# Audio tower on one core: the first mixture's shared first layer on the array's four quarters, with a new order of steps

**Profile.** How to read it: one execution, slowest core, us unless ns; L and a number is a source line. 1 busy time by engine, 2 the same in 40 slices (tenths; PEclk the granted TensorE clock), 3 DMA queues, 4 the chain that set the end, 5 groups by cost and what they waited for, 6 DMA issues and landing times.

```text
span 1845.1 us, 40736 instructions
## 1 busy us (share of the span) xinstructions
PE 1750.1 (95%) x13216; PEld 897.1 (49%) x13216; DVE 1235.2 (67%) x3335; ACT 1013.9 (55%) x1956; POOL 415.5 (23%) x431
## 2 busy tenths in 40 slices
PE   4678899999999999999999999999999999999886
PEld 2234445555555455555554555555555555544431
DVE  3235667777777777777777777777777777776652
ACT  2134465565555655656566566665665666555542
POOL 1001112222122222221222222212222222122221
PEclk8659899999999999999999999999999999999997
DMA  2000221212222212122221222222212122222222
GB/s 95 6 17 17 60 51 35 63 39 61 62 62 62 45 41 56 43 62 62 62 62 39 46 51 48 62 62 62 60 36 51 46 53 62 57 58 57 58 46 51
DMA packets 82247, 95.46 MB, mean 52 GB/s; under 512 B 23952, under 2 KB 81680, under 8 KB 82064
## 3 DMA queue, kind: packets, MB, share of 16 engines
q1 hardware_dynamic: 82192, 94.76, 22.5%
HBM read 89.70 MB, written 5.03 MB: 51 GB/s over the span
## 4 chain that ended last, share of the span: by engine, by line
PE 80%; issue 13%; POOL 3%; DVE 2%; ACT 2%; POOLq 1%; DMA 0%; DVEq 0%; SPq 0%; ACTq 0%
PE p_in L709 10%; PE p_out L724 9%; PE p_bc L546 6%; PE p_conv L485 6%; PE p_bc L553 6%; PE p_win L662 6%; PE p_bc L536 3%; PE p_win L680 3%; PE p_bc L595 3%; PE p_win L670 3%; PE p_bc L561 3%; PE p_bc L635 3%; PE p_bc L618 3%; PE p_conv L502 1%; PE p_win L663 1%
## 5 line engine op out<-in xcount | busy, mean ns | idle before, releaser
L938 ACT ACTIVATE hid_e<-p_in 128x936 f32<-128x936 f32 x256 | 242.8, 948 | 99.1 <-PE p_in L709 88.8
L709 PE MATMUL p_in<-scaled,plain 64*128 64x468 f32 x1024 | 268.1, 586 | 9.2 <-ACT hid_e L938 4.2
L724 PE MATMUL p_out<-hid_e,plain 128*64 128x468 f32 x1024 | 252.5, 573 | 0.0
L1060 DVE TENSOR_TENSOR omega<-p_bc,plain 117x936 f32<-117x936 f32 x128 | 144.9, 1132 | 124.2 <-PE p_bc L546 120.9
L1216 POOL TENSOR_TENSOR rstdF<-varF,minus_half 117x4 f32<-117x4 f32 x32 | 32.9, 1027 | 856.2 <-DVE varF L1043 856.2
L1168 DVE TENSOR_TENSOR scaled<-featsE,w_allE 128x468 f32<-128x468 f32 x256 | 173.7, 689 | 15.9 <-issue 6.0
L1147 DVE TENSOR_REDUCE neg_max<-p_win 128x8 f32<-128x512 f32 x128 | 88.1, 688 | 95.6 <-PE p_win L663 95.3
L553 PE MATMUL p_bc<-omega,normedB 117*64 117x468 f32 x512 | 132.9, 598 | 13.5 <-DVE omega L1060 13.5
L546 PE MATMUL p_bc<-queries,featsB 64*117 64x468 f32 x512 | 138.3, 616 | 7.8 <-ACT zed L837 6.3
L1222 POOL TENSOR_TENSOR k_head<-k_win,plain 128x512 f32<-128x512 f32 x128 | 132.2, 1061 | 55.3 <-ACT k_win L901 55.3
L662 PE MATMUL p_win<-k_head,q_bd 128*128 128x512 f32 x256 | 139.3, 626 | 0.0
(11 more groups left out here) (207 smaller groups left out, 3279.4 us busy)
## 6 DMA issues: line engine op xcount, KB each, us to landing
w_allE<-w_dramE SPq DMA_DIRECT2D x128, 468.0 KB, 6.2
w_allC<-w_dramC SPq DMA_DIRECT2D x128, 117.0 KB
x_in<-x_dram SPq DMA_DIRECT2D x32, 250.0 KB
out_dram<-y_out SPq DMA_DIRECT2D x32, 117.0 KB
plain<-plain_dram SPq DMA_DIRECT2D x1, 2175.0 KB, 11.7
w_dramE<-w_rowsE SPq DMA_DIRECT2D x32, 29.2 KB, 1.8
w_biasE<-w_dramE SPq DMA_DIRECT2D x32, 29.2 KB, 6.0
h_all<-last_dram SPq DMA_DIRECT2D x1, 520.0 KB, 12.2
```

Of the source, the lines that this page charges most:

```text
L709: last = mm(e_in[i][:, 0:N], pl("w1e", j * 128, 128, rows), scaled[j % 4][rows, :], start=True, stop=True)
L724: last = mm(p_out[rows, 0:N], pl("w2e", e * F, F), hid_e[j % 2][:, i * N:(i + 1) * N], start=(j == 0), stop=(j == NPAIR - 1))
L938: fn(hid_e[j % 2][:, :].rearrange("p (i n) -> p i n", i=2), p_in[:, :].rearrange("p (i c) -> p i c", i=2)[:, :, 0:N], ACT.Relu).then_inc(e ...
L1060: v.tensor_tensor(omega[tok, :].rearrange("u (q p t) -> u q p t", q=2, p=NP0), p_bc[tok, :].rearrange("u (q c) -> u q c", q=2)[:, :, 0:N]. ...
```

**Starting point.**

- median of 3 runs: 1848.15 us (1843.04 to 1851.21)
- profiled execution: 1847.07 us, span 1845.1 us
- PE (TensorE matmul) busy: 1750.1 us, 95% of the span
- DVE (VectorE) busy: 1235.2 us, 67%
- ACT (ScalarE) busy: 1013.9 us, 55%
- POOL (GpSimd) busy: 415.5 us, 23%
- chain of waits, by engine: PE 80%, issue 13%, POOL 3%, DVE 2%, ACT 2%
- granted TensorE clock, mean: 0.967

**Computes.**

```python
h = tok(x)                      # convolution of 9 taps, 117 tokens x 64 features remain
h = h + attn0(layernorm(h))     # 8 heads, causal, no softmax
h = h + ffn0(layernorm(h))      # the shared MLP below + top 2 of 4 experts
h = h + attn1(layernorm(h))     # windows of 64 tokens, 8 heads
h = h + ffn1(layernorm(h))      # top 2 of 16 experts, layernorm

def _shared_mlp(x, W1, b1, W2, b2, W3, b3):     # 64 -> 64 -> 128 -> 64
    h = jax.nn.relu(x @ W1 + b1)
    h = jax.nn.relu(h @ W2 + b2)
    return h @ W3 + b3
```

**Patch.** The two matmuls of the shared first layer (64 features in, 64 out, 234 tokens each, both from the lower row half, all into `bc[0]`) become four of 117 tokens: each uses one row half and one column half of the array, the products of the lower rows go to `bc[0]` and those of the upper rows to `bc[1]`. Its weights are therefore laid on both partition halves, and ScalarE's eviction reads columns 0 to 116 of both banks. The order strings of all five engines are laid anew. On TensorE the loop is cut at another place (the lags of the steps that come behind the cut fall by one), and taken around the loop these steps stand elsewhere: `A.conv` between `C.out` and `B.feat` instead of between `D.flip.2` and `C.h2s`; the stretch from `E.in.2` to `A.out`; `D.v` before `E.in.6`.

```diff
@@ -80,32 +80,32 @@
 
 ORDER = {
     "sp": (
-        "A.load.0+0 E.keep.0+5 E.spread.0+5 F.store.0+7 C.spread.0+3 E.spread.1+5"),
+        "E.spread.0+6 C.spread.0+4 F.store.0+8 A.load.0+0 E.spread.1+6 E.keep.0+5"),
     "pe": (
-        "C.hs.0+4 D.mix.1+5 E.in.0+6 C.h2.0+4 C.h2.1+4 A.power.0+1 D.score.3+5 D.flip.2+5 A.conv.0+1 "
-        "C.h2s.0+4 E.in.1+6 D.mix.2+5 C.mlp.0+4 E.out.0+6 D.flip.3+5 C.out.0+4 E.in.2+6 D.mix.3+5 B.feat.0+2 "
-        "E.out.1+6 D.project.0+5 B.query.0+2 E.in.3+6 D.out.0+5 B.query.1+2 A.out.0+1 D.feat.0+4 E.in.4+6 "
-        "B.omega.0+2 D.qk.0+4 E.out.2+6 B.zed.0+2 E.out.3+6 E.feat.0+5 B.omega.1+2 E.gate.0+5 E.in.5+6 "
-        "B.zed.1+2 E.out.4+6 B.omega.2+2 E.in.6+6 D.v.0+4 E.out.5+6 B.zed.2+2 E.rows.0+5 D.score.0+4 "
-        "C.feat.0+3 B.omega.3+2 E.in.7+6 C.gate.0+3 B.zed.3+2 E.out.6+6 B.r.0+2 D.flip.0+4 B.out.0+2 "
-        "D.score.1+4 C.h1.0+3 D.mix.0+4 E.out.7+6 C.rows.0+3 C.h1.1+3 D.score.2+4 D.flip.1+4 A.load.0+0 "
-        "E.fold.0+6"),
+        "C.h2s.0+4 E.in.1+6 D.mix.2+5 C.mlp.0+4 E.out.0+6 D.flip.3+5 C.out.0+4 A.conv.0+1 B.feat.0+2 "
+        "D.mix.3+5 E.in.2+6 B.query.0+2 D.project.0+5 E.out.1+6 D.out.0+5 E.in.3+6 B.query.1+2 D.feat.0+4 "
+        "A.out.0+1 E.in.4+6 B.omega.0+2 D.qk.0+4 E.out.2+6 B.zed.0+2 E.out.3+6 E.feat.0+5 B.omega.1+2 "
+        "E.gate.0+5 E.in.5+6 B.zed.1+2 E.out.4+6 B.omega.2+2 D.v.0+4 E.in.6+6 E.out.5+6 B.zed.2+2 E.rows.0+5 "
+        "D.score.0+4 C.feat.0+3 B.omega.3+2 E.in.7+6 C.gate.0+3 B.zed.3+2 E.out.6+6 B.r.0+2 D.flip.0+4 "
+        "B.out.0+2 D.score.1+4 C.h1.0+3 D.mix.0+4 E.out.7+6 C.rows.0+3 C.h1.1+3 D.score.2+4 D.flip.1+4 "
+        "A.load.0+0 E.fold.0+6 C.hs.0+3 D.mix.1+4 E.in.0+5 C.h2.0+3 C.h2.1+3 A.power.0+0 D.score.3+4 "
+        "D.flip.2+4"),
     "act": (
-        "E.in.0+6 C.h2.0+4 C.h2.1+4 B.square.0+2 A.gate.0+1 D.flip.2+5 C.h2s.0+4 E.in.1+6 C.mlp.0+4 "
-        "C.square.0+3 D.flip.3+5 E.in.2+6 B.feat.0+2 D.square.0+4 A.fold.0+1 D.project.0+5 B.query.0+2 "
-        "E.in.3+6 B.query.1+2 E.square.0+5 D.feat.0+4 D.k.0+4 E.in.4+6 B.zed.0+2 E.feat.0+5 E.gate.0+5 "
-        "E.in.5+6 B.zed.1+2 D.q.0+4 E.top.0+5 D.v.0+4 E.rows.0+5 B.zed.2+2 E.in.6+6 C.feat.0+3 C.soft.0+3 "
-        "B.zed.3+2 B.r.0+2 E.in.7+6 D.flip.0+4 C.top.0+3 C.h1.0+3 A.load.0+0 C.rows.0+3 C.h1.1+3 E.dup.0+5 "
-        "D.flip.1+4 F.square.0+6 C.hs.0+3 A.high.0+0"),
+        "C.h2.0+4 E.in.0+6 C.h2.1+4 B.square.0+2 D.flip.2+5 C.h2s.0+4 A.gate.0+1 C.mlp.0+4 E.in.1+6 "
+        "D.flip.3+5 B.feat.0+2 D.square.0+4 A.fold.0+1 E.in.2+6 D.project.0+5 B.query.0+2 A.load.0+0 E.in.3+6 "
+        "E.square.0+5 B.query.1+2 D.feat.0+4 D.k.0+4 B.zed.0+2 E.in.4+6 E.feat.0+5 E.gate.0+5 E.in.5+6 "
+        "B.zed.1+2 D.q.0+4 E.top.0+5 D.v.0+4 B.zed.2+2 E.rows.0+5 E.in.6+6 C.feat.0+3 C.soft.0+3 B.zed.3+2 "
+        "E.in.7+6 B.r.0+2 D.flip.0+4 C.top.0+3 C.h1.0+3 C.rows.0+3 C.h1.1+3 E.dup.0+5 D.flip.1+4 C.hs.0+3 "
+        "F.square.0+6 A.high.0+0 C.square.0+2"),
     "dve": (
-        "A.low.0+1 D.mix.1+5 A.power.0+1 F.var.0+7 B.center.0+2 C.center.0+3 B.var.0+2 C.h2.0+4 C.h2.1+4 "
-        "A.gate.0+1 E.mul.2+6 F.scale.0+7 D.score.3+5 D.mix.2+5 E.mul.3+6 E.mul.4+6 B.scale.0+2 C.out.0+4 "
-        "D.center.0+4 D.mix.3+5 D.var.0+4 A.fold.0+1 E.mul.5+6 C.var.0+3 D.scale.0+4 D.out.0+5 E.center.0+5 "
-        "C.scale.0+3 E.var.0+5 A.out.0+1 B.omega.0+2 E.mul.6+6 E.scale.0+5 B.omega.1+2 E.top.0+5 B.omega.2+2 "
-        "E.weights.0+5 E.mul.7+6 D.score.0+4 B.omega.3+2 C.gate.0+3 C.soft.0+3 C.top.0+3 B.out.0+2 "
-        "C.weights.0+3 D.score.1+4 D.mix.0+4 E.sum.0+6 D.score.2+4 E.mul.0+5 A.load.0+0 E.mul.1+5"),
+        "F.scale.0+7 D.mix.2+5 B.var.0+2 A.gate.0+1 E.mul.2+6 E.mul.3+6 B.scale.0+2 C.out.0+4 D.center.0+4 "
+        "D.mix.3+5 D.var.0+4 A.fold.0+1 E.mul.4+6 D.scale.0+4 E.mul.5+6 D.out.0+5 E.center.0+5 E.mul.6+6 "
+        "E.mul.7+6 E.var.0+5 A.load.0+0 A.out.0+1 E.scale.0+5 B.omega.0+2 C.var.0+3 B.omega.1+2 E.top.0+5 "
+        "B.omega.2+2 E.weights.0+5 C.scale.0+3 D.score.0+4 B.omega.3+2 C.gate.0+3 C.soft.0+3 C.top.0+3 "
+        "B.out.0+2 C.weights.0+3 C.center.0+2 D.score.1+4 D.mix.0+4 E.sum.0+6 E.mul.0+5 D.score.2+4 D.mix.1+4 "
+        "A.low.0+0 E.mul.1+5 A.power.0+0 F.var.0+6 B.center.0+1 C.h2.0+3 C.h2.1+3 D.score.3+4"),
     "pool": (
-        "F.finish.0+7 B.rstd.0+2 D.rstd.0+4 C.rstd.0+3 E.rstd.0+5 D.k.0+4 F.rstd.0+6 A.power.0+0"),
+        "F.finish.0+7 D.rstd.0+4 E.rstd.0+5 D.k.0+4 C.rstd.0+3 A.power.0+0 F.rstd.0+6 B.rstd.0+1"),
 }
 
 STAGES = 1 + max(int(word.split("+")[1]) for words in ORDER.values() for word in words.split())
@@ -598,9 +598,11 @@
             def h1_shared(n, k):
                 pe.wait_ge(h1_made, n(2))
                 nc.tensor.nop(nofuse=True)
-                for i, rows in enumerate(halves):
-                    last = mm(bc[0][rows, 0:H2], pl("w1s", rows=low), feats["C"][low, i * H2:(i + 1) * H2], start=True,
-                              stop=True)
+                for i, to in enumerate(halves):
+                    for j, rows in enumerate(halves):
+                        b = 2 * i + j
+                        last = mm(bc[j][to, 0:L], pl("w1s", rows=rows), feats["C"][rows, b * L:(b + 1) * L], start=True,
+                                  stop=True)
                 last.then_inc(hs_psum, 1)
 
             def rows(n, s):
@@ -879,7 +881,8 @@
             def h1_shared(n, k):
                 act.wait_ge(hs_psum, n())
                 act.wait_ge(h2s_psum, n.prev())
-                fn(hid_s[:, :], bc[0][:, 0:H2], ACT.Relu, bias=pl("b1c", E0, 1)).then_inc(hs_made, 1)
+                fn(hid_s[:, :].rearrange("p (j t) -> p j t", j=2), p_bc[:, :].rearrange("p (j c) -> p j c", j=2)[:, :, 0:L], ACT.Relu,
+                   bias=pl("b1c", E0, 1)).then_inc(hs_made, 1)
 
             def h2(n, p):
                 act.wait_ge(h2_psum, n(2, p + 1))
@@ -1271,7 +1274,7 @@
         put(p, PLAIN_AT, "w3c", i["L0_ffn_eW3"][x], (x // 2) * F, 64 * (x % 2))
         put(p, PLAIN_AT, "b1c", i["L0_ffn_eb1"][x][:, None], x)
         put(p, PLAIN_AT, "b2c", i["L0_ffn_eb2"][x][:, None], x // 2, 64 * (x % 2))
-    put(p, PLAIN_AT, "w1s", i["L0_ffn_sW1"])
+    put(p, PLAIN_AT, "w1s", _stack(i["L0_ffn_sW1"]))
     put(p, PLAIN_AT, "b1c", np.tile(i["L0_ffn_sb1"], 2)[:, None], E0)
     put(p, PLAIN_AT, "w2s", _stack(i["L0_ffn_sW2"]))
     put(p, PLAIN_AT, "b2c", i["L0_ffn_sb2"][:, None], 2)
```

**Outcome.** The kernel now needs 1.0% less time.

| | before | after |
|---|---|---|
| median | 1850.16 us (1843.04 to 1851.54, 6 runs) | 1829.47 us (1825.83 to 1835.11, 6 runs) |
| ratio after / before, 95% interval | | 0.9897 (0.9873 to 0.9921) |
| span of the profiled execution | 1845.1 us | 1825.5 us |
| PE busy | 1750.1 us | 1736.3 us |

What follows compares the result with a forecast made beforehand. TensorE was taken to set the pace, its time per group of four sequences counting 32 times. 1848 - 6 - 10 = 1832 us; with small waits taking some back, 1835 us was predicted, range 1820 to 1850.

Steps and rivals of the forecast that it cites:

- The shared first layer: Shared layer on TensorE: four quarter products take 0.36 us a group instead of 0.54, 6 us less in all.
- The neighbours: TensorE order: two queries fall from 1.05 to about 0.79 us, one expert product rises 0.79 to 0.98; 10 us less.
- Taken as neutral: TensorE order: D.project and E.out.1 only change places, and D.v and E.in.6 swap; no time gained or lost.
- The wait that could have turned it: Second shared layer (C.h2s) waits for ScalarE's evictions: 1 us a group adds 32 us, giving 1864 us; slower had chance 0.12.
- The step that failed: Small waits in the tighter order take back some of the gain: 3 us, from 1832 to 1835 us.
- its reading of the slices: TensorE is busy nine tenths or more from the fourth slice to the third from the end.

**Why the prediction was right in direction and size, and where a step failed.**

**The main cause.** Most of the gain is TensorE's own time per group of four sequences: the shared first layer takes less on four quarters, and in the new order more products follow one of the same tiling (the same row and column parts of the array). In the middle of the run the period fell from 52.879 to 52.355 us, 0.524 us a group, which over 32 groups would be 16.8 us, of 19.6 us between the profiled executions (1845.1 and 1825.5 us). With the quarters alone the period fell by 0.177 us and the kernel took 1841.11 us against 1847.48; with the new order alone it fell by 0.349 us and the kernel took 1838.25 us. The two periods' falls add up to the whole. The two falls of the median, 6.4 and 9.2 us, add up to 15.6 us, of 20.7 us from 1850.16 to 1829.47; with intervals of 0.2% on each ratio, that difference is not shown to be real.

**The shared first layer.** The prediction took 0.36 us for four quarter products instead of 0.54 for two halves of twice the columns, from another step with eight records; 6 us in all. The trace shows 0.36, and with the quarters alone the ratio was 0.9969, about 5.7 us. That the figure came out to the hundredth is partly luck, as the step it was taken from streams 64 columns a product and not 117. The columns of a product were halved and the time fell by a third. The Trainium skill, TensorEngine Tiling (Array Packing), section Key Properties, states that tiles operate independently. The trace agrees in so far as 468 columns over four quarters took 0.36 us and 468 columns over two took 0.54.

**The neighbours.** The prediction said that a query product falls from 1.05 to 0.79 us behind an expert product on the same row halves, twice, and that one expert product rises from 0.79 to 0.98: 0.33 us a group, 10 us. Measured: 1.05 to 0.85 and 1.06 to 0.79 for the queries, 0.79 to 0.98 for the expert product, so these three terms give 0.28 us. The order as a whole gave 0.349 us; that this lies so near 0.33 is partly luck, as the B features behind the convolution gave 0.12 us that the prediction did not see, and other steps took some back. Nor is all of the second query's 0.27 us shown to come from its neighbour: before the change its weight load also waited for ScalarE's eviction of the first query, which ended at 1031.32, 0.05 us ahead of the load. In a kernel that set the two queries behind other tilings again, with their inputs ready about 1 us before, they took 1.00 and 0.98 us instead of 0.85 and 0.79. The clean case is the kernel in which two other pairs of like tiling were parted and nothing waits: it lost 0.32 us a group (1838.49 us, ratio 0.996 instead of 0.9897). The first weight load of a product moved there leads its matmul by 0.20 us behind like tiling and, with the pair parted, by 0.01 us behind another, which the prediction did not have. The Trainium skill, TensorEngine Tiling (Array Packing), section Key Properties, says that a change of the tiling mode drains TensorE; the trace agrees, with these two leads.

**Taken as neutral.** Project and the expert output product changed places in their pair: the first rose from 0.40 to 0.56 us, the second fell from 0.94 to 0.78, so it was neutral. The swap of D.v and E.in.6 was not: the stretch from B.omega.2's start to E.out.5's grew from 2.12 to 2.19 us. The B features behind the convolution, 0.52 us before and 0.40 after, go the other way. Both are small.

**The wait that could have turned it.** The other side was a wait of the second shared layer for ScalarE, 1 us a group. It did not come: that layer took 0.60 us from end to end in both kernels, and TensorE's waits from 300 to 1500 us add up to nothing.

**The step that failed.** The prediction gave 3 us back for small waits in the tighter order and went from its sum of 1832 to 1835 us. In the middle there are no such waits, and the measured median, 1829.47 us, lies below the sum: a fall of 13 us was forecast and 20.7 us was measured. A smaller slip is its reading of the slices: TensorE is busy nine tenths or more from the sixth slice to the fourth from the end, not from the fourth to the third from the end. So more of the start lies outside the full stretch than it said, and the sum left the start and the end out. The 2.8 us beyond 16.8 come from there. In the start the new cut of the loop does one thing that can be named: VectorE now splits the second group's input before its late preparation of weights, and TensorE's wait for it at the start fell from 6.83 to 1.39 us. Timeline of the kernel before, then of the changed one:

```profile
26.96 0.68 DVE L994 TENSOR_TENSOR x_lo<-p_conv,x_hi 128x500 fp32r<-128x500 f32 x1
...
27.70 0.55 PE L476 MATMUL p_conv<-sq_sum,plain 125*117 125x4 f32 x2 [6.83 <-DVE x_lo L994]
```

```profile
21.36 0.68 DVE L997 TENSOR_TENSOR x_lo<-p_conv,x_hi 128x500 fp32r<-128x500 f32 x1 [1.87 <-ACT x_hi L766]
...
22.09 0.56 PE L476 MATMUL p_conv<-sq_sum,plain 125*117 125x4 f32 x2 [1.39 <-DVE x_lo L997]
```

Of these 5.4 us nothing is left when the shared layer runs for the first time, at 113.98 us before and 113.80 after: in between the granted clock was low (0.66 before and 0.58 after from 40 to 80 us). The next run of that layer comes at 165.69 and 162.15 us, with a clock of 0.82 before and 0.91 after from 120 to 160 us. From the first to the fifth run of the layer the changed kernel took 7.4 us less (202.27 against 209.69 us), where four times 0.524 would be 2.1. The last three periods took 0.4 us more (146.23 against 145.81 us), so the end gave some of it back. The kernel with two pairs parted, which has the changed kernel's order but for one swap, took 208.60 us for the same four periods, at a granted clock of 0.77 from 100 to 200 us against 0.88 in the changed kernel. This points to the clock of one execution for a good part of what the start gained; how much of it is the order's was not settled.

**What to carry to other kernels.**

On a full TensorE, lay the steps so that products of the same tiling (same row and column parts of the array) follow each other: each border between tilings cost 0.15 to 0.19 us in the kernels that parted such pairs. Count the borders of an order as one counts waits, and keep some long step to put where an inserted neighbour used to hide a wait. Small products on half the array can be cut onto its quarters, but expect to save less than half of their time: a third here.

**What the runs showed that was not expected.**

- With the convolution back in its old place TensorE paused once a group, for about 2.25 us, and the kernel took 1919.06 us. Over the 3.4 us behind three pauses in a row the granted clock was 1.00, 0.73 and 0.52, where the stretch before had 1.00, and those groups took 54.76, 56.32 and 56.20 us. So part of the loss is this clock and not the pause, and pauses of one length did not all bring it.
- In the six runs of the changed kernel the time goes with the mean granted clock: 1825.83 us at 0.969, 1831.4 at 0.964, 1835.11 at 0.961. A spread of 9 us, nearly half of what the change brought, so one run on each side would not have settled it.
- A swap that was meant to part three pairs cost 0.49 us a group for the pairs and 0.8 more, most of it from the step that waits for ScalarE's eviction of the queries onwards (1865.91 us in all). In an order this tight, moving one step moves the other engines' work as well.
